# Local attention: the remainder of the queries and keys by a product with minus the identity, written by ACT

## The chip, the cores and the metric

The kernel runs on all 8 cores of one Trainium2 chip. Each core computes one of the 8 batch elements, 1024 tokens of 128 features, with no traffic between the cores. The time is the device time of the slowest core in microseconds (us), as the median of several runs.

## The reference

Four residual layers follow each other: linear attention, a feed-forward network, local attention, a second feed-forward network. The change lies in the third. Cut to what matters:

```python
def _L1_attn_ref(x, Wqkv, bqkv, Wgate, bgate, Wout, bout, pos_bias, offsets):
    qkv = x @ Wqkv.T + bqkv
    q, k, v = jnp.split(qkv, 3, axis=-1)          # 16 heads of 8 features
    K_all = k[:, :, idx_c, :]                     # keys at 68 distances, up to 192 back
    V_all = v[:, :, idx_c, :]
    scores = jnp.einsum('bhnd,bhnod->bhno', q, K_all) * scale + pos_bias.T[None, :, None, :]
    scores = jnp.where(valid[None, None], scores, -jnp.inf)
    alpha = jax.nn.softmax(scores, axis=-1)
    out = jnp.einsum('bhno,bhnod->bhnd', alpha, V_all)
    gate = jax.nn.sigmoid(x @ Wgate.T + bgate)
    return flat * gate @ Wout.T + bout
```

## The kernel before, in words

All of a core's data stay in on-chip memory. The tokens are handled in two halves of 512 (c = 0, 1). To keep float32 accuracy with the faster float32r products, a number is split into an upper part, rounded to float32r, and the remainder; `three` (line 89) forms a product of two split factors in three matmuls.

For local attention the 16 heads are taken in four groups g of four, each head in 32 rows of a 128-row block. In these 32 rows the 8 features stand three times, so that one product sums up upper times upper, upper times remainder and remainder times upper. So one third of the rows of a block has to hold the remainder of the query (or the key), and the others the value itself. A **cat** step makes such a block of 128 x 512, for queries or keys (`which` = QUERY or KEY) of one half and one group, 16 blocks in all:

- PE forms x times the weights in a bank by three 128x512 matmuls (`wa_pe`, "cat", lines 91 to 93).
- ACT writes into `upper`, by an Identity with a scale column and a bias column, the rounded value in the rows that are to hold the remainder, and zero in the rest (line 1200). `upper` has two buffers.
- DVE writes the block, bank + bias - upper, to `kcat` or `qcat` (line 1239), and signals `cat_ready`.

The bank belongs to a ring of three banks (3, 4, 5), in which cat, v, gate and prob steps take turns by their order in the program (`ring_bank`, `ring_free`); a step waits until the step three places ahead of it in the ring has been taken out of its bank. The first four cats have banks of their own (`EARLY_BANKS`).

What follows a cat: for one pair (c, g), a **turn** n of eight, SP copies the query block to `q_apart` (line 997) and the key block to `k_apart` (line 1010), four transfers each, spread to block-diagonal form. In eight **top** steps of a turn PE multiplies `q_apart` by `kcat` (line 1108) and DVE takes the largest score of each query with the bias (line 1268). **negate** and **spread** bring minus the largest to POOL (line 1044), **place** by PE into bank 7 (line 1118), and **settle** by DVE into spare rows of `qcat` (line 1288). A **prob** step lets PE add up the bias and the scores in a ring bank (lines 1134, 1141), and ACT takes exp of it (line 1218). **weigh** multiplies by v, **collect**, **back** and **project_out** finish. **fill** are matmuls whose results nobody reads (line 1060), put ahead of some steps.

The order of the steps is one list for all engines. Each engine walks through it and issues its part of each step, so every queue is in order. In `attention_order` each step has a time written by hand, and the list is sorted by it; the tail and the turn (transposition) of the first feed-forward's second half lie among the attention steps. The first four cats ("early": keys and queries of groups 0 and 1 in half 0) are hung on steps of the first feed-forward instead: two on its last hidden blocks, two behind its down projection OUT (32 matmuls of 128x128, lines 752 and 754). Before OUT comes `clear`, in which POOL clears buffers.

Of the kernel before, what the change touches and what calls it, by code (L numbers as in the profile page):

```python
# [15 lines left out]
F32R = mybir.dt.float32r  # L16
I32 = mybir.dt.int32
ALU = mybir.AluOpType
ACT = mybir.ActivationFunctionType

CORES = 8
P = 128
# [33 lines left out]
def f32(ap):  # L56
    return ap.bitcast(F32)
# [18 lines left out]
def span(c):  # L76
    return slice(c * CH, (c + 1) * CH)


def xspan(c):  # L80
    first = KB + c * (CH + KB)
    return slice(first, first + CH)
# [17 lines left out]
def build(nc, a, out, table):  # L100
    with ExitStack() as ctx:
        def sem(name):
            return ctx.enter_context(nc.semaphore(name))

        def sb(name, shape, dt=F32):
            return ctx.enter_context(nc.sbuf_tensor(name, shape, dt))
# [6 lines left out]
        ps = ctx.enter_context(nc.psum_tensor("ps", [P, 8, CH], F32))  # L113


        ident, turned = sb("ident", [P, P]), sb("turned", [P, P], F32R)
# [24 lines left out]
        bqk, bqk_low, low = sb("bqk", [P, 2, NG]), sb("bqk_low", [P, 2, NG]), sb("low", [P, 2])  # L141
# [52 lines left out]
        upper = place("upper", 20 * K, 2, CH, dt=F32R)  # L194
# [6 lines left out]
        rden1 = sb("rden1", [P, TC * 4, 2, 1])  # L201
        ot = xn[:, TC:NT, :].rearrange("p t d -> p (t d)")[:, 0:CH]
# [39 lines left out]
        proj_mm, upper_ready, cat_ready = sem("proj_mm"), sem("upper_ready"), sem("cat_ready")  # L242
        v_mm, v_ready, gate_mm, gate_ready = (sem(s) for s in ("v_mm", "v_ready", "gate_mm", "gate_ready"))
# [563 lines left out]
        QUERY, KEY = 0, 1  # L807
# [33 lines left out]
        EARLY_CATS = [("cat", 0, which, g) for g in range(2) for which in (KEY, QUERY)]  # L841

        def attention_order():
# [5 lines left out]
            def at(time, *step):  # L849
                timed.append((time, len(timed), step))  # L850
            for c, g, time in ((0, 2, -0.5), (0, 3, 0.0), (1, 0, 0.46), (1, 1, 0.66), (1, 2, 1.0), (1, 3, 1.2)):
                at(time, "cat", c, KEY, g)
                at(time + 0.08, "cat", c, QUERY, g)
# [34 lines left out]
        def feed_forward(i, others):  # L888
# [12 lines left out]
            **{(HIDDEN, 1, 2, o + 2): [cat] for o, cat in enumerate(EARLY_CATS[:2])},  # L901
            (OUT, 1): EARLY_CATS[2:] + [("clear", 1)]})

# [34 lines left out]
        def ring_bank(step):  # L938
            return EARLY_BANKS[RING_AT[step]] if step in EARLY_CATS else SCORES + RING_AT[step] % 3

# [122 lines left out]
        def wa_pe(pe, step):  # L1063
            what = step[0]
            if what == "cat":

                _, c, which, g = step
                if CAT_AT[step] == 0:
# [4 lines left out]
                      (xt_hi[:, xspan(c)], xt_lo[:, xspan(c)])).then_inc(proj_mm, 1)  # L1073
            elif what == "v":
# [115 lines left out]
        def wa_act(act, step):  # L1190
            what = step[0]
            if what == "cat":
# [5 lines left out]
                if n >= 2:  # L1198
                    act.wait_ge(cat_ready, n - 1)
                nc.scalar.activation(upper[:, n % 2, :], ps[:, ring_bank(step), :], ACT.Identity,  # L1200
                                     bias=bqk_low[:, which, g:g + 1], scale=low[:, which:which + 1]).then_inc(upper_ready, 1)
            elif what == "gate":
# [25 lines left out]
        def wa_dve(dve, step):  # L1228
# [5 lines left out]
            if what == "cat":  # L1234

                _, c, which, g = step
                n = CAT_AT[step]
                dve.wait_ge(upper_ready, n + 1)
                nc.vector.scalar_tensor_tensor(out=(qcat, kcat)[which][:, g, span(c)], in0=ps[:, ring_bank(step), :],
                                               scalar=bqk[:, which, g:g + 1], in1=f32(upper[:, n % 2, :]),  # L1240
                                               op0=ALU.add, op1=ALU.subtract).then_inc(cat_ready, 1)
            elif what == "v":
# [81 lines left out]
        with nc.Block() as block:  # L1324
# [48 lines left out]
            def _(pool):  # L1373
# [8 lines left out]
                nc.gpsimd.memset(f32(rden_parts), 0.0).then_inc(pool_set, 1)  # L1382
                pool.dma_start(headsel, a["headsel"].rearrange("p (f c) -> p f c", f=NF)).then_inc(headsel_in, 16)
# [136 lines left out]
```

## Time and profile before

| | us |
|---|---|
| median of 3 runs | 336.33 (336.22 to 337.34) |
| the profiled execution | 336.98 |
| its span on the slowest core (core 6) | 335.1 |
| spans of the eight cores | 330.6, 332.4, 333.2, 331.0, 331.6, 333.2, 335.1, 331.9 |
| mean granted TensorE clock of the cores | 0.979 to 0.988 |

| engine | busy us | share of the span | instructions |
|---|---|---|---|
| PE (matmul) | 292.8 | 87% | 1975 |
| PEld (weight load, beside PE) | 234.0 | 70% | 1975 |
| DVE (VectorE) | 204.9 | 61% | 703 |
| ACT (ScalarE) | 157.6 | 47% | 250 |
| POOL (GpSimd) | 80.4 | 24% | 78 |

The chain that ended last goes through PE for 48% of the span, DVE 21%, "issue" (waits for nothing that the profile shows) 9%, transfers 8%, ACT 6%, POOL 5%. The cat steps lie between 138 and 216 us. Times in rows are microseconds from the span's start, on core 6.

How to read the rows: a row of the instructions in order has its start, its length, the engine, the line, the operation, what it writes and reads, its shape, how many were merged (x3), and in brackets how long the engine had been idle before and what ended that. A row of the chain of waits has start, length and what the chain goes through there; SPq is SP's queue of transfer issues, a DMA row runs from an issue to its landing. In the rows every cat's three products stand as L91, L92, L93.

### The profile page before, as it was taken

To read this page: it belongs to the slowest core of one execution; us is meant where nothing else is said; L and a number is where in the kernel's file an instruction comes from. 1 tells how busy PE (TensorE), PEld (TensorE's weight loads), DVE (VectorE), ACT (ScalarE), POOL (GpSimd) and SP (SyncE) were. 2 spreads that over 40 slices of the span, in tenths; PEclk is the share of its full clock that TensorE was granted. 3 is DMA by queue.
4 is the path that set the end of the run, shared out by engine and by line. 5 is a ranking of instruction groups with operands and counts; after the bars stand their busy time and mean duration, and the time that the engine had idled before them with its cause. 6 is when DMAs were issued, how large, how long until landed. Compare 5 with 4: busy or idle time off the path is not lost.

```text
span 335.1 us, 5412 instructions; the slowest of 8 cores (330.6 to 335.1 us)
## 1 busy us (share of the span) xinstructions
PE 292.8 (87%) x1975; PEld 234.0 (70%) x1975; DVE 204.9 (61%) x703; ACT 157.6 (47%) x250; POOL 80.4 (24%) x78
## 2 busy tenths in 40 slices
PE   0899998999899999898885989899978888989991
PEld 0389975799677878686763867788856566767881
DVE  1730011659979668667895657778737637585854
ACT  1455236420266766811262446524424648657850
POOL 2197400051411101522217020423024600110101
PEclk9999999999999999999999899999979999999997
DMA  5899900000000000033213034612970000000011
GB/s 144 211 256 273 215 11 2 2 2 0 0 2 1 2 0 0 2 53 73 34 23 70 3 65 87 127 31 27 234 175 0 2 2 0 0 3 1 0 33 31
DMA packets 41043, 18.41 MB, mean 55 GB/s; under 512 B 28868, under 2 KB 37944, under 8 KB 41016
## 3 DMA queue, kind: packets, MB, share of 16 engines
q1 hardware_dynamic: 36520, 10.90, 16.5%
q0 software_dynamic: 4208, 6.51, 7.5%
q10 hardware_dynamic: 288, 0.65, 0.8%
q8 instruction: 16, 0.26, 0.3%
q14 instruction: 11, 0.09, 0.1%
HBM read 12.88 MB, written 0.58 MB: 40 GB/s over the span
## 4 chain that ended last, share of the span: by engine, by line
PE 48%; DVE 21%; issue 9%; DMA 8%; ACT 6%; POOL 5%; SPq 2%; POOLq 0%; ACTq 0%; DVEq 0%
PE ps L438 4%; PE ps L91 4%; DMA bias_k_lo<-bias_by_distance 4%; PE ps L1160 3%; DVE stats L261 3%; PE ps L93 3%; PE ps L92 3%; PE ps L717 3%; PE ps L718 3%; PE ps L1134 2%; PE ps L537 2%; DMA dist<-in_dist 2%; POOL rstd L280 2%; DVE ps L1268 2%; PE ps L1108 2%
## 5 line engine op out<-in xcount | busy, mean ns | idle before, releaser
L280 POOL TENSOR_TENSOR rstd<-rstd,minus_half 128x4 f32<-128x4 f32 x18 | 19.0, 1054 | 145.4 <-DVE rstd L267 145.4
L717 PE MATMUL ps<-hid_hi,h 128*128 128x512 f32 x128 | 51.1, 400 | 0.6 <-DVE hid_lo L804 0.4
L1268 DVE CUSTOM_DVE_ANT_0 ps<-ps,bias_q 128x224 f32<-128x224 f32 (+6 forms) x128 | 43.9, 398 | 12.6 <-PE ps L1108 12.1
L718 PE MATMUL ps<-hid_lo,h 128*128 128x512 f32 x128 | 50.7, 396 | 0.0
L1218 ACT ACTIVATE prob<-ps 128x512 f32<-128x512 f32 (+2 forms) x46 | 24.6, 540 | 32.7 <-PE ps L1141 32.3
L779 ACT ACTIVATE hid_hi<-ps,ff_scale 128x512 fp32r<-128x512 f32 x32 | 22.3, 697 | 16.5 <-PE ps L718 16.5
L1141 PEld LDWEIGHTS ps<-qcat,k_apart 128*128 128x128 f32 x152 | 24.8, 192 | 7.0 <-issue 2.2
L717 PEld LDWEIGHTS ps<-hid_hi,h 128*128 128x128 f32 x128 | 24.2, 189 | 7.5 <-DVE hid_lo L804 1.1
L804 DVE TENSOR_TENSOR hid_lo<-gelu,hid_hi 128x512 fp32r<-128x512 f32 x32 | 21.5, 690 | 12.2 <-ACT gelu L783 12.2
L1044 POOL TENSOR_TENSOR spread<-negpair,own_query 128x1024 fp32r<-128x1024 f32 x8 | 15.3, 1910 | 54.9 <-DVE negpair L1280 54.9
L718 PEld LDWEIGHTS ps<-hid_lo,h 128*128 128x128 f32 x128 | 24.1, 188 | 5.5
L1141 PE MATMUL ps<-qcat,k_apart 128*128 128x256 f32 (+3 forms) x152 | 26.5, 277 | 1.2 <-DVE qcat L1288 0.6
L1108 PE MATMUL ps<-kcat,q_apart 128*128 128x224 f32 (+6 forms) x128 | 24.8, 283 | 2.6 <-DMA q_apart<-qcat 2.5
L1108 PEld LDWEIGHTS ps<-kcat,q_apart 128*128 128x128 f32 x128 | 21.2, 194 | 6.9 <-issue 2.4
L1200 ACT ACTIVATE upper<-ps,bqk_low,low 128x512 fp32r<-128x512 f32 x16 | 12.4, 778 | 24.0 <-PE ps L93 23.9
L783 ACT ACTIVATE gelu<-ps,ff_scale 128x512 f32<-128x512 f32 x32 | 22.3, 696 | 2.1 <-DVE hid_lo L804 2.0
L794 DVE SCALAR_TENSOR_TENSOR full<-ps,ff_scale,gated 128x512 f32<-128x512 f32 x16 | 12.0, 750 | 14.3 <-ACT gated L768 13.6
L1060 PE MATMUL ps<-wqk_hi 128*128 128x512 f32 x54 | 18.3, 440 | 2.4 <-DVE z L1318 2.3
L1134 PE MATMUL ps<-bias_k_hi,turned 128*128 128x512 f32 (+1 forms) x46 | 18.7, 407 | 1.8 <-DVE prob L1298 1.6
L1218 ACT ACTIVATE prob<-prob 128x512 f32<-128x512 f32 x18 | 11.2, 629 | 16.4 <-DVE prob L1298 16.4
L1268 DVE DVE_READ_ACCUMULATOR2_ANT top<- 128x1 f32 x128 | 18.0, 140 | 0.1
L1134 PE MATMUL ps<-bias_k_lo,turned 128*128 128x512 f32 (+1 forms) x46 | 17.4, 379 | 0.0
(170 smaller groups left out, 656.5 us busy)
## 6 DMA issues: line engine op xcount, KB each, us to landing
h<-in_L_h1t POOLq DMA_DIRECT2D x2, 1024.0 KB, 11.9
h<-in_L_h2t POOLq DMA_DIRECT2D x2, 1024.0 KB, 12.6
q_apart<-qcat SPq DMA_DIRECT2D x32, 64.0 KB, 2.3
k_apart<-kcat SPq DMA_DIRECT2D x16, 88.0 KB, 4.3
bias_k_lo_raw<-bias_by_distance SPq DMA_DIRECT2D x2, 512.0 KB, 15.8
k_apart<-kcat SPq DMA_DIRECT2D x16, 64.0 KB, 2.1
x<-in_x SPq DMA_DIRECT2D x2, 256.0 KB, 6.7
wk_raw<-in_L_WK ACTq DMA_DIRECT2D x1, 512.0 KB, 9.0
```

Source lines behind the costliest of these rows:

```text
L280: nc.gpsimd.tensor_tensor(rstd[:, cols], rstd[:, cols], minus_half[:, :], ALU.pow).then_inc(rstd_ready, 1)
L717: pe.matmul(ps[:, bank, :], w[:, k, o * P:(o + 1) * P], hid_hi[i][src][:, k, :], start=(k == 0), stop=False)
L718: return pe.matmul(ps[:, bank, :], w[:, k, o * P:(o + 1) * P], hid_lo[i][src][:, k, :], start=False, stop=(k == NB - 1))
L779: nc.scalar.activation(hid_hi[i][layer % 2][:, o, :], ps[:, bank, :], ACT.Gelu, scale=scale[:, 1 + layer, o:o + 1]).then_inc(s.gelu_hi, 1)
L783: nc.scalar.activation(gelu[i][:, n % 2, :], ps[:, bank, :], ACT.Gelu, scale=scale[:, 1 + layer, o:o + 1]).then_inc(s.gelu_full, 1)
L804: nc.vector.tensor_tensor(hid_lo[i][layer % 2][:, o, :], gelu[i][:, n % 2, :], f32(hid_hi[i][layer % 2][:, o, :]), ALU.subtract).then_inc( ...
L1060: pe.matmul(ps[:, bank, :], wqk_hi[:, 0, 0, :], wqk_hi[:, 1, :, :].rearrange("p g n -> p (g n)"), start=True, stop=True)
L1108: mm = pe.matmul(ps[:, k % 3, s * QWIN:s * QWIN + cols], q_apart[n % 2][:, 2 * u + s, :], kcat[:, g, lo:lo + cols], start=True, stop=True)
L1134: pe.matmul(both, turned[:, :], bias[:, pair:pair + 1, 0:wide].broadcast_to([P, 2, wide]), start=(k == 0), stop=False, skip_group_check=True)
L1141: mm = pe.matmul(o[:, part], k_apart[n % 4][:, p % 2, j - base // KB, :], qcat[:, TURNS[n][1], c * CH + queries.start:c * CH + queries.sto ...
L1218: nc.scalar.activation(prob[:, k % SLOTS, cols], scores, ACT.Exp).then_inc(prob_ready, 1)
L1268: nc.vector.tensor_tensor_reduce(out=o, in0=o, in1=backwards(bias_q[:, g, 0:cols]), scale=1.0, scalar=-FAR, op0=ALU.add, op1=ALU.max, accu ...
```

## The change

Steps **less** are added, one for each cat. PE multiplies `upper` by a matrix `minus_one` (minus the identity, float32r) and adds the product to the bank that holds the cat, which turns its rows into the remainder where upper isn't zero. ACT then writes the bank with the bias to `kcat` or `qcat`; DVE no longer takes part. `cat_ready` is now signalled by ACT, and the buffers of `upper` come free with the product (`less_mm`). POOL makes `minus_one` from `ident` near the program's start, ahead of nine of its loads. In the attention's order a less stands 0.05 behind its cat; the early ones are put by hand.

```diff
@@ build
+        minus_one = sb("minus_one", [P, P], F32R)
+        EARLY_LESS = [("less",) + cat[1:] for cat in EARLY_CATS]
@@ attention_order
             for c, g, time in ((0, 2, -0.5), (0, 3, 0.0), (1, 0, 0.46), (1, 1, 0.66), (1, 2, 1.0), (1, 3, 1.2)):
-                at(time, "cat", c, KEY, g)
-                at(time + 0.08, "cat", c, QUERY, g)
+                for which, begin in ((KEY, time), (QUERY, time + 0.08)):
+                    at(begin, "cat", c, which, g)
+                    at(begin + 0.05, "less", c, which, g)
@@ the steps of the first feed-forward
-            **{(HIDDEN, 1, 2, o + 2): [cat] for o, cat in enumerate(EARLY_CATS[:2])},
-            (OUT, 1): EARLY_CATS[2:] + [("clear", 1)]})
+            (HIDDEN, 1, 2, 2): EARLY_CATS[:1], (HIDDEN, 1, 2, 3): EARLY_CATS[1:2] + EARLY_LESS[:1],
+            (OUT, 1): EARLY_LESS[1:2] + EARLY_CATS[2:] + [("clear", 1)] + EARLY_LESS[2:]})
@@ wa_pe
+            elif what == "less":
+                cat = ("cat",) + step[1:]
+                n = CAT_AT[cat]
+                if n == 0:
+                    pe.wait_ge(minus_one_set, 1)
+                pe.wait_ge(upper_ready, n + 1)
+                pe.matmul(ps[:, ring_bank(cat), :], minus_one[:, :], upper[:, n % 2, :], start=False, stop=True,
+                          skip_group_check=True).then_inc(less_mm, 1)
@@ wa_act
                 if n >= 2:
-                    act.wait_ge(cat_ready, n - 1)
+                    act.wait_ge(less_mm, n - 1)
                 nc.scalar.activation(upper[:, n % 2, :], ps[:, ring_bank(step), :], ACT.Identity,
                                      bias=bqk_low[:, which, g:g + 1], scale=low[:, which:which + 1]).then_inc(upper_ready, 1)
+            elif what == "less":
+                cat = ("cat",) + step[1:]
+                _, c, which, g = cat
+                act.wait_ge(less_mm, CAT_AT[cat] + 1)
+                nc.scalar.activation((qcat, kcat)[which][:, g, span(c)], ps[:, ring_bank(cat), :], ACT.Identity,
+                                     bias=bqk[:, which, g:g + 1]).then_inc(cat_ready, 1)
@@ wa_dve
-            if what == "cat":
-                _, c, which, g = step
-                n = CAT_AT[step]
-                dve.wait_ge(upper_ready, n + 1)
-                nc.vector.scalar_tensor_tensor(out=(qcat, kcat)[which][:, g, span(c)], in0=ps[:, ring_bank(step), :],
-                                               scalar=bqk[:, which, g:g + 1], in1=f32(upper[:, n % 2, :]),
-                                               op0=ALU.add, op1=ALU.subtract).then_inc(cat_ready, 1)
@@ gpsimd, behind the clearing of rden_parts
+                pool.wait_ge(ident_in, 16)
+                nc.gpsimd.tensor_scalar(minus_one[:, :], ident[:, :], -1.0, None, ALU.mult).then_inc(minus_one_set, 1)
                 pool.dma_start(headsel, a["headsel"].rearrange("p (f c) -> p f c", f=NF)).then_inc(headsel_in, 16)
```

The change renumbers lines: the products of line 1060 are at 1064 after it, tops 1108 at 1121, placing 1118 at 1131, the scores' 1134 and 1141 at 1147 and 1154, upper 1200 at 1213, exp 1218 at 1237, OUT's 752 and 754 at 754 and 756. The new product is line 1085, ACT's write line 1219.

PE behind the first feed-forward's down projection, up to the first top of turn 0; before:

```order
L754 MATMUL ps<-w,hid_lo_88 128x128
L91 MATMUL ps<-xt_hi,wqk_hi 128x512 [waits xt_ready]
L92 MATMUL ps<-xt_lo,wqk_hi 128x512
L93 MATMUL ps<-xt_hi,wqk_lo 128x512
L91 MATMUL ps<-xt_hi,wqk_hi 128x512 [waits xt_ready]
L92 MATMUL ps<-xt_lo,wqk_hi 128x512
L93 MATMUL ps<-xt_hi,wqk_lo 128x512
L1060 MATMUL ps<-wqk_hi 128x512 [waits cat_ready]
L1060 MATMUL ps<-wqk_hi 128x512 x5
L1108 MATMUL ps<-kcat,q_apart_49 128x32 [waits q_apart_in0]
```

The same place now:

```order
L756 MATMUL ps<-w,hid_lo_88 128x128
L1085 MATMUL ps<-upper,minus_one 128x512 [waits upper_ready]
L91 MATMUL ps<-xt_hi,wqk_hi 128x512 [waits xt_ready]
L92 MATMUL ps<-xt_lo,wqk_hi 128x512
L93 MATMUL ps<-xt_hi,wqk_lo 128x512
L91 MATMUL ps<-xt_hi,wqk_hi 128x512 [waits xt_ready]
L92 MATMUL ps<-xt_lo,wqk_hi 128x512
L93 MATMUL ps<-xt_hi,wqk_lo 128x512
L1085 MATMUL ps<-upper,minus_one 128x512 [waits upper_ready] x2
L1064 MATMUL ps<-wqk_hi 128x512 [waits cat_ready]
L1064 MATMUL ps<-wqk_hi 128x512 x5
L1121 MATMUL ps<-kcat,q_apart_49 128x32 [waits q_apart_in0]
```

The product for the first query block (Q, group 0) stands behind all of OUT; those of the third and fourth cat stand right behind these cats' own products, ahead of the fills and tops. The product for the first key block stands ahead of OUT.

ACT over the same place and up to the first exponentials; before:

```order
L1200 ACTIVATE upper<-ps,bqk_low,low 128x512 [waits proj_mm]
L1200 ACTIVATE upper<-ps,bqk_low,low 128x512 [waits cat_ready,proj_mm] x4
L1205 ACT_TABLE_LOAD
L1205 ACTIVATE gate_t<-ps,bg 128x512 [waits gate_mm]
L1200 ACTIVATE upper<-ps,bqk_low,low 128x512 [waits cat_ready,proj_mm]
L1218 ACT_TABLE_LOAD
L1218 ACTIVATE prob<-ps 128x512 [waits probs_mm] x2
L1200 ACTIVATE upper<-ps,bqk_low,low 128x512 [waits cat_ready,proj_mm]
```

Now, from the cat of the keys of group 3 on:

```order
L1213 ACTIVATE upper<-ps,bqk_low,low 128x512 [waits less_mm,proj_mm]
L1237 ACT_TABLE_LOAD
L1237 ACTIVATE prob<-ps 128x512 [waits probs_mm]
L1219 ACTIVATE kcat<-ps,bqk 128x512 [waits less_mm]
L1237 ACTIVATE prob<-ps 128x512 [waits probs_mm]
L1213 ACTIVATE upper<-ps,bqk_low,low 128x512 [waits less_mm,proj_mm]
L1237 ACTIVATE prob<-ps 128x512 [waits probs_mm]
L1219 ACTIVATE qcat<-ps,bqk 128x512 [waits less_mm]
```

The write of the key block of group 3 stands behind the table load and the first exponential, and the cat of the queries of group 3, which uses the same bank, waits for it.

PE around the keys' cat of half 1, group 3, in turn 5, now (before, the row of line 1085 wasn't there, and the rest stood in the same order):

```order
L91 MATMUL ps<-xt_hi,wqk_hi 128x512 [waits cat_ready,xt_ready]
L92 MATMUL ps<-xt_lo,wqk_hi 128x512
L93 MATMUL ps<-xt_hi,wqk_lo 128x512
L1121 MATMUL ps<-kcat,q_apart_50 128x224 [waits top_taken]
L1121 MATMUL ps<-kcat,q_apart_50 128x224
L1085 MATMUL ps<-upper,minus_one 128x512 [waits upper_ready]
L1147 MATMUL ps<-bias_k_hi,turned 128x512 [waits prob_ready]
```

Between a cat and its less there is only one top here, two matmuls.

## Rows read from the trace of the kernel before

**Rows 1.** The chain of waits, 138 to 222 us.

```profile
161.83 3.47 DMA q_apart<-qcat
...
178.96 3.13 POOL xn L375 x4
...
190.71 0.76 DVE qcat L1239
```

**Rows 2.** PE's instructions in order of time, from OUT's end to the first top.

```profile
144.67 0.45 PE L91 MATMUL ps<-xt_hi,wqk_hi 128*128 128x512 f32 x1
...
145.19 0.39 PE L93 MATMUL ps<-xt_hi,wqk_lo 128*128 128x512 f32 x1
...
147.65 0.41 PE L1108 MATMUL ps<-kcat,q_apart 128*128 128x32 f32 x2
```

**Rows 3.** ACT in order of time, at the third and fourth cat.

```profile
145.62 1.48 ACT L1200 ACTIVATE upper<-ps,bqk_low,low 128x512 fp32r<-128x512 f32 x2 [3.03 <-PE ps L93]
```

**Rows 4.** SP's queue in order of time, the query block of turn 0.

```profile
143.41 2.71 SPq L997 DMA_DIRECT2D q_apart<-qcat  x4
```

**Rows 5.** DVE in order of time, its first top.

```profile
148.32 0.24 DVE L1268 CUSTOM_DVE_ANT_0 ps<-ps,bias_q 128x32 f32<-128x32 f32 x1
```

**Rows 6.** PE in order of time, the queries' cat of group 2 and behind it.

```profile
157.84 0.40 PE L93 MATMUL ps<-xt_hi,wqk_lo 128*128 128x512 f32 x1
158.07 0.22 PE L91 MATMUL ps<-wvg_hi,xt_hi 128*128 128x128 f32 x1
...
159.87 0.40 PE L91 MATMUL ps<-xt_hi,wvg_hi 128*128 128x512 f32 x1
```

**Rows 7.** ACT in order of time, turns 2 to 5.

```profile
169.10 1.09 ACT L1218 ACTIVATE prob<-ps 128x512 f32<-128x512 f32 x2
...
188.27 0.78 ACT L1200 ACTIVATE upper<-ps,bqk_low,low 128x512 fp32r<-128x512 f32 x1 [0.71 <-PE ps L93]
...
201.85 0.69 ACT L1205 ACTIVATE gate_t<-ps,bg 128x512 f32<-128x512 f32 x1 [0.69 <-PE ps L93]
...
205.23 0.60 ACT L1218 ACTIVATE prob<-ps 128x512 f32<-128x512 f32 x1 [0.16 <-PE ps L1141]
```

**Rows 8.** PE in order of time, turns 2 to 5.

```profile
168.72 0.47 PE L91 MATMUL ps<-xt_hi,wqk_hi 128*128 128x512 f32 x1
...
169.94 0.38 PE L1108 MATMUL ps<-kcat,q_apart 128*128 128x224 f32 x2
...
188.97 0.42 PE L91 MATMUL ps<-xt_hi,wqk_hi 128*128 128x512 f32 x1
...
197.24 0.45 PE L1108 MATMUL ps<-kcat,q_apart 128*128 128x224 f32 x2 [1.59 <-DMA q_apart<-qcat]
...
206.04 0.48 PE L91 MATMUL ps<-xt_hi,wqk_hi 128*128 128x512 f32 x1
```

**Rows 9.** DVE in order of time, the sixth top of turn 2.

```profile
172.59 0.39 DVE L1268 CUSTOM_DVE_ANT_0 ps<-ps,bias_q 128x224 f32<-128x224 f32 x1
```

**Rows 10.** ACT in order of time, at the last two cats.

```profile
210.97 0.78 ACT L1200 ACTIVATE upper<-ps,bqk_low,low 128x512 fp32r<-128x512 f32 x1
...
215.56 0.60 ACT L1218 ACTIVATE prob<-ps 128x512 f32<-128x512 f32 x1 [1.49 <-PE ps L1141]
```

**Rows 11.** PE in order of time, behind the last cat.

```profile
215.58 0.40 PE L1134 MATMUL ps<-bias_k_hi,turned 128*128 128x512 f32 x1
...
217.83 0.63 PE L1169 MATMUL ps<-ident,xn 128*128 128x128 f32 x4 [1.17 <-DVE qcat L1288]
```

**Rows 12.** POOL and ACT in order of time, near the program's start.

```profile
22.92 1.71 POOL L1392 TENSOR_SCALAR wqk_lo_raw<-wqk_lo_raw 128x512 f32<-128x512 f32 x1
...
25.75 1.04 ACT L564 CAST wqk_hi<-wqk_lo_raw 128x1024 fp32r<-128x1024 f32 x1
```

**Rows 13.** A stretch of two us: length, PE busy (instructions), granted clock, DMA, GB/s.

```profile
184.00:186.00 2.00, 1.90 (x6) 0.55 0.00 0
```

**Rows 14.** The chain of waits, 217 to 280 us.

```profile
232.00 11.91 DMA bias_k_lo<-bias_by_distance
```

More of the change, by code:

```diff
@@ L242, in build @@
         proj_mm, upper_ready, cat_ready = sem("proj_mm"), sem("upper_ready"), sem("cat_ready")
+        minus_one_set, less_mm = sem("minus_one_set"), sem("less_mm")
         v_mm, v_ready, gate_mm, gate_ready = (sem(s) for s in ("v_mm", "v_ready", "gate_mm", "gate_ready"))
@@ L1233, in wa_dve @@
                     nc.vector.memset(vhalf[KB * a2:KB * (a2 + 1), :, :, 2 * HD + a2:2 * HD + a2 + 1], 1.0).then_inc(v_fixed, 1)
-            if what == "cat":
-                _, c, which, g = step
-                n = CAT_AT[step]
-                dve.wait_ge(upper_ready, n + 1)
-                nc.vector.scalar_tensor_tensor(out=(qcat, kcat)[which][:, g, span(c)], in0=ps[:, ring_bank(step), :],
-                                               scalar=bqk[:, which, g:g + 1], in1=f32(upper[:, n % 2, :]),
-                                               op0=ALU.add, op1=ALU.subtract).then_inc(cat_ready, 1)
-            elif what == "v":
+            if what == "v":
                 _, c, b = step
```

## The prediction

> **What bounds the kernel now.** I read the per-core spans and clocks first (the table above has them): the cores lie close together, so one core stands for all. Then the chain of waits between 138 and 222 us, where all sixteen cat steps lie: DVE, ACT, SP's transfers, POOL and PE take turns on it, and no engine bounds the stretch alone. Then the instructions of each engine in order of time. Three things are to be seen. Many links are a query block: it ends the wait for a transfer that PE needs before the tops of a turn (the transfer at 161.83 and the block at 190.71 in [rows 1]). Where DVE is on the chain, it is mostly with its own tops and tails, not with the subtraction of 0.75 us that is taken away. And PE, which gets more work, seldom waits long. Below, K and Q with group numbers are the cat steps; a difference of up to 0.3% (1.0 us) I call no change, since a measurement here can tell no less.
>
> **What one cat costs, before and after.** Before: the third product's start to ACT's start 0.43 (145.19 to 145.62, [rows 2, 3]), ACT's upper 0.78, DVE's subtraction 0.76 [rows 1]: with small gaps 2.0 us. After: the same up to upper, then a product with minus the identity (PE's pitch is 0.23, 157.84 to 158.07 in [rows 6]), 0.43 until ACT starts, and ACT's write. The trace has that form of write: one bias column, no scale column, 512 wide, 0.69 us in [rows 7]. Its bounds are 0.60 (no column, half of the pair at 169.10 and a little more) and 0.78 (both columns). I take 0.69. So a cat without any waiting becomes 0.4 us longer, and takes 0.23 of PE and 0.69 of ACT in place of 0.75 of DVE. On two in-order queues the places decide more than the durations.
>
> A rule of the Trainium skill speaks against the change: "ScalarE: Activation LUTs", Rules for kernel authors, wants additions on VectorE and not on ScalarE. By the rows the two engines differ by 0.07 us in ACT's favour, so I give the rule no term.
>
> **First stretch, to the tops of turn 2: +3.8 us.** The first product with minus the identity (K0) stands ahead of the down projection: +0.23 on PE. The second (Q0) stands behind its 32 products, so it starts at 144.67 + 0.23 = 144.90 [rows 2]. ACT writes the block from 145.33 to 146.02, and SP issues at 146.06 what it issued at 143.41 [rows 4]. Before, the transfer had landed when PE took the first top at 147.65 [rows 2], 4.24 later; now that is 150.30, and with the 0.41 of the products DVE starts at 150.7 in place of 148.32 [rows 5]. That is +2.4, though DVE has two subtractions less to do: it has nothing else to begin. DVE's tops then run back to back up to spread 0, so place 0 moves by as much. K2's product stands on PE right behind: +0.23. For Q2 the product stands behind the first v window and a top, 158.07 to 159.87 [rows 6]. From the third product's start to SP it was 0.43 + 0.78 + 0.76 and gaps, 2.02; it is 0.23 + 1.80 + 0.43 + 0.69 + 0.04 = 3.19: +1.17. Sum 2.4 + 0.23 + 1.17 = 3.8.
>
> **Turn 2 and the tail: -0.6.** Here DVE is the chain until POOL's normalization at 178.96 [rows 1], and it loses two subtractions, 1.3 us of pace. But Q3 takes K3's bank. K3 is now freed by a write that stands on ACT behind the first exponential: 169.10 + 0.49 + 0.69 = 170.28, so PE starts Q3 at 170.40 in place of 168.72 [rows 7, 8]. The top behind it moves from 169.94 to 171.62, and DVE can take it at 172.02 in place of 172.59 [rows 9]: only 0.57 is won.
>
> **Turn 4: +1.0.** K0's product waits for upper, 188.27 + 0.78 = 189.05; it ends at 189.38, and Q0 starts with a restart gap 0.48 later than at 188.97 [rows 7, 8]. From upper's end to SP it was 0.78 and is 0.07 + 0.43 + 0.15 (the exponential ahead of the write) + 0.69 = 1.34. PE waits 1.59 there for that transfer (197.24 in [rows 8]), so 0.45 + 0.56 = 1.0 shows in full.
>
> **Turn 5: +2.1.** Here PE is nearly full. Q1's product is ahead of the gate and its table loads: +0.23. Q2 takes K2's bank, freed at 205.23 + 0.23 + 0.49 + 0.69 = 206.64: Q2 starts at 206.72 in place of 206.04 [rows 7, 8], +0.45 beyond the 0.23. Q2's own product: +0.29. K3's product comes up on PE just when ACT's upper starts (210.97, [rows 10]), so PE waits 0.8 and works 0.23, with the gap +1.1. Q3's product +0.23, and the probability step behind it needs Q3's bank: the write is 215.56 + 0.49 + 0.69 = 216.74, PE goes on at 216.81 in place of 215.58 [rows 10, 11], +1.0 more. In return the 1.17 that PE waits for DVE's settle before 217.83 [rows 11] go, since DVE arrives earlier and PE later. 0.23 + 0.45 + 0.29 + 1.1 + 0.23 + 1.0 - 1.17 = 2.1.
>
> **Costed at nothing.** Minus the identity is made on POOL from ident, a quarter of POOL's 3.13 for four such operations [rows 1], 0.78. It delays the scaling of wqk from 22.92 + 1.71 = 24.63 to 25.41, and ACT's copy that needs it starts at 25.75 [rows 12]; with that cover gone it costs at most 0.78. POOL's nine loads behind it come 0.78 later, needed tens of us on. Behind 217.83 all work follows PE's order and moves as a whole.
>
> **Sum.** 3.8 - 0.6 + 1.0 + 2.1 = +6.3. The profiled execution took 336.98, its span 335.1 and 1.9 around it, 0.65 above the median of 336.33. I expect 343.3 for such an execution and 342.6 for the median.
>
> The Trainium skill, "TensorE: Matmul & The Clock Gate", Back-to-back issue gap, gives some 131 ns for each 512-wide product in a sustained stream; with eight such products on the path the sum would be an estimated 0.8 us lower. The rows show 0.23, and the 0.23 stands.
>
> **Bounds.** Product: 0.23 in a stream, 0.41 where it restarts after a wait. Write: 0.60 to 0.78, five on the path, -0.45 to +0.45. The transfer of turn 2 took 3.47 from its last issue to its landing [rows 1], the longest of its kind. If it lands sooner, the tops of turn 1 on DVE take over; they move by 2.9 (2.4 and two products), so 0.9 of the 3.8 would not show. A lost wait may have been counted twice in turn 5: -1.
>
> **Rivals.** *Less waiting than I count* (chance 0.24): the short landing, the fast write and half of turn 5's new waits hold: 6.3 - 0.9 - 0.45 - 1.4 = +3.5, 339.9. For it speaks that my clock of turn 5 goes through eight in-order meetings; against, that the first stretch alone has 3.8.
>
> *Clock* (0.14): PE's longer waits at 150, 168 and 198 make the granted clock fall once more. After the idle stretch up to 184.10 it was 0.55 [rows 13]; four us at that level do the work of 2.2, so one more fall costs 1.8: 344.4. Against it: the 1.59 of wait at 197.24 brought none.
>
> *Given back by the late bias* (0.07): this one ends not slower. Its transfer is on the chain for 11.91 us at 232 [rows 14], beside the weights of the last feed-forward that POOL issues. These waits sit on the same PE stream, but w1 to w3 hang on spread 4, before turn 5's new waits. If thereby the rows of the bias find the queues free and the transfer takes less than 5.6 us, the 6.3 are covered; from there on it is faster. I price it at 6.0 given back, 336.6. Against it: h1 and h2, the larger loads, move with the tops.
>
> *Relief alone* (0.05): the tops' start is set by DVE after all, the products hide in PE's waits, and only the 0.6 and the 1.17 are left: 334.6. It decides if SP's first issue is not later than 143.8. The order of PE's queue speaks against it.
>
> *The change doesn't do what it says* (0.02): a product that adds to a closed bank would be no saving if DVE's instruction remained; the order has none, so this only stands for surprises, 336.3.
>
> **How the numbers follow.** The forecast, 341 to 344, has 0.48. The range takes in the first two rivals, 338.5 to 345.0; the last three, 0.14, are outside. Faster 0.05, no change 0.09 (the late bias and the surprises), slower 0.86, the forecast and the first two rivals.
>
> **What would show it.** Right: SP's first query transfer starts near 146, PE's first top near 150.3, DVE idle before it; the top of turn 2 near 169.1, that of turn 4 near 201.5; in turn 5 a PE wait on ACT ahead of K3's product and ahead of the probability step behind Q3's; none on DVE's settle; 16 ACT writes of 0.69. Wrong: a first top before 149, or a stretch behind 224 us that is shorter than before by over 2 us. An offset near 4 at place 0 already would mean that I missed a wait in front.

## The result, and the profile after

The changed kernel takes 341.65 us (median of four executions), beside 336.27 for the kernel before on the same chip: ratio 1.0122, 95% interval 1.0067 to 1.0177. The forecast was 342.6 with a range of 338.5 to 345.0. One of the four executions, 351.35, was in a slower state that the kernel before shows at times too, with one die at a lower clock, so all ratios and all times from here on, the table's too, leave such executions out. The other three took 342.57, 340.73 and 339.29, with the median at 340.73, 4.5 above the kernel before; the ratio makes it 4.1, with an interval of 2.3 to 6.0. The profiled execution is the one of 342.57, with a span of 340.8 on the slowest core.

The longest waits of PE (core 2, 140 to 226 us) say where it now stands still: what it waits for, in total, how often, the longest.

```profile
PE ps L1121 <- DMA q_apart<-qcat: 2.7, 3, 1.1
PE ps L1131 <- POOL spread L1048: 2.6, 2, 1.6
PE ps L1085 <- ACT upper L1213: 1.5, 4, 0.7
PE ps L91 <- ACT kcat L1219: 1.4, 2, 1.1
PE ps L390 <- POOL xn L377: 0.9, 2, 0.4
PE ps L1147 <- ACT qcat L1219: 0.8, 1, 0.8
```

Three of the six are new kinds: for the upper part ahead of a product (L1085), and twice for ScalarE's write that frees a bank (L91, L1147). The wait of 1.17 for DVE's settle [rows 11] is gone.

PE, ACT, SP and DVE in order of time, where the first transfer is made. This answers to [rows 2 to 5]:

```profile
146.86 0.28 PE L756 MATMUL ps<-w,hid_lo 128*128 128x128 f32 x1
146.97 0.44 PE L1085 MATMUL ps<-upper,minus_one 128*128 128x512 f32 x1
...
148.99 0.50 PE L1085 MATMUL ps<-upper,minus_one 128*128 128x512 f32 x1 [0.17 <-ACT upper L1213]
149.69 0.50 PE L1085 MATMUL ps<-upper,minus_one 128*128 128x512 f32 x1 [0.20 <-ACT upper L1213]
...
152.40 0.41 PE L1121 MATMUL ps<-kcat,q_apart 128*128 128x32 f32 x2 [0.85 <-DMA q_apart<-qcat]
```

```profile
147.46 0.69 ACT L1219 ACTIVATE qcat<-ps,bqk 128x512 fp32r<-128x512 f32 x1 [2.21 <-PE ps L1085]
```

```profile
148.17 5.41 SPq L1001 DMA_DIRECT2D q_apart<-qcat  x8
```

```profile
152.84 0.20 DVE L1279 CUSTOM_DVE_ANT_0 ps<-ps,bias_q 128x32 f32<-128x32 f32 x1 [5.61 <-PE ps L1121]
```

The product of the first queries (146.97) stands behind the last product of OUT, ACT waits 2.21 for it, SP issues as soon as the write is done (148.17), and the first top starts 4.23 later. DVE, relieved of its work, waits 5.61.

Turn 5 on PE, and below it the two writes of ACT that it waits for. This answers to [rows 8, 10, 11]:

```profile
211.62 0.47 PE L91 MATMUL ps<-xt_hi,wqk_hi 128*128 128x512 f32 x1 [0.20 <-ACT kcat L1219]
...
217.81 0.50 PE L1085 MATMUL ps<-upper,minus_one 128*128 128x512 f32 x1 [0.66 <-ACT upper L1213]
...
222.26 0.40 PE L1085 MATMUL ps<-upper,minus_one 128*128 128x512 f32 x1
...
223.69 0.50 PE L1147 MATMUL ps<-bias_k_hi,turned 128*128 128x512 f32 x1 [0.81 <-ACT qcat L1219]
```

```profile
210.79 0.68 ACT L1219 ACTIVATE kcat<-ps,bqk 128x512 fp32r<-128x512 f32 x1
...
222.96 0.68 ACT L1219 ACTIVATE qcat<-ps,bqk 128x512 fp32r<-128x512 f32 x1
```

**Marks.** Totals scatter by 1 to 2 us or more, so I also compare marks: the time from the start of the first keys' (K0's) products on PE to an instruction, read in the order of time on every core, and the median of the eight. The columns are SP's first query transfer, place 0, the first top of turn 2, places 2 and 3, back 0, and PE's last instruction; then the median time, and the ratio to the kernel before on the same chip. The runs used several chips, on which the kernel before took 336.18 to 337.70, so times of different rows are compared by their ratios.

| kernel | SP 0 | place 0 | top, turn 2 | place 2 | place 3 | back 0 | last | us | ratio |
|---|---|---|---|---|---|---|---|---|---|
| before | 4.65 | 17.14 | 26.62 | 45.38 | 61.52 | 79.06 | 186.44 | 336.27 | 1 |
| the change | 7.34 | 19.62 | 29.80 | 48.08 | 64.46 | 83.86 | 191.86 | 340.73 | 1.0122 |
| e1 Q0 inside OUT | 5.55 | 18.54 | 28.75 | 47.03 | 63.16 | 82.56 | 189.81 | 341.57 | 1.0119 |
| e2 and Q2 sooner | 5.55 | 18.54 | 28.55 | 47.19 | 63.02 | 82.43 | 190.37 | 342.02 | 1.0120 |
| e3 first four by DVE | 4.66 | 17.14 | 27.31 | 45.58 | 62.04 | 81.45 | 189.13 | 339.60 | 1.0047 |
| e4 first four by ACT | 7.34 | 19.62 | 29.19 | 47.98 | 63.75 | 81.30 | 189.74 | 338.56 | 1.0027 |
| e7 before, 16 products | 4.89 | 18.08 | 28.08 | 47.07 | 63.79 | 81.78 | 189.68 | 339.45 | 1.0069 |
| e8 no products | 5.02 | 17.30 | 26.81 | 45.08 | 61.09 | 78.89 | 186.47 | 336.39 | 0.9990 |
| e9 last four by DVE | 7.34 | 19.63 | 30.15 | 48.41 | 64.67 | 82.22 | 189.59 | 339.17 | 1.0028 |
| e10 products later | 7.34 | 19.62 | 29.81 | 48.10 | 63.80 | 83.43 | 191.61 | 340.76 | 1.0115 |
| e11 before, 32 products | 5.12 | 18.99 | 29.10 | 48.33 | 65.19 | 84.11 | 193.01 | 341.73 | 1.0182 |
| e12 before, fills | 4.65 | 17.13 | 26.85 | 47.58 | 62.43 | 79.96 | 188.41 | 338.35 | 1.0001 |
| e13 before, fills apart | 4.65 | 17.14 | 26.79 | 45.56 | 59.71 | 77.26 | 185.37 | 335.38 | 0.9966 |
| e14 change, fills | 7.34 | 19.62 | 29.82 | 48.10 | 63.20 | 82.61 | 190.72 | 340.32 | 1.0094 |

### The profile page after: what moved, and what is told of

Read it like the earlier page. It is cut to its first block, busy times and chain, and to the rows that moved or that the text cites. A ratio compares the mean times of both kernels' runs of the same rounds, so it can differ in the third digit from the quotient of the medians.

```text
span 340.8 us, 5446 instructions; the slowest of 8 cores (335.6 to 340.8 us)
## 1 busy us (share of the span) xinstructions
PE 297.4 (87%) x1991; PEld 236.8 (69%) x1991; DVE 195.0 (57%) x687; ACT 167.3 (49%) x266; POOL 80.8 (24%) x79
## 4 chain that ended last, share of the span: by engine, by line
PE 53%; DVE 19%; issue 9%; ACT 7%; POOL 6%; DMA 4%; SPq 1%; POOLq 0%; ACTq 0%; DVEq 0%
PE ps L1173 4%; PE ps L440 4%; PE ps L91 4%; PE ps L92 3%; PE ps L93 3%; PE ps L1147 3%; DVE stats L263 3%; PE ps L719 3%; PE ps L720 3%; DMA dist<-in_dist 3%; PE ps L1121 3%; PE ps L1154 3%; PE ps L539 2%; DVE ps L1279 2%; POOL rstd L282 2%
## 5 line engine op out<-in xcount | busy, mean ns | idle before, releaser
L1147 PE MATMUL ps<-bias_k_hi,turned 128*128 128x512 f32 (+1 forms) x46 | 18.8, 409 | 2.5 <-DVE prob L1309 1.5
L1064 PE MATMUL ps<-wqk_hi 128*128 128x512 f32 x54 | 17.0, 410 | 1.4 <-DVE z L1329 1.4
L576 ACT ACTIVATE q<-ps 128x512 f32<-128x512 f32 x16 | 9.6, 602 | 16.1 <-PE ps L93 15.8
```

Of the source, the lines that this page charges most:

```text
L1064: pe.matmul(ps[:, bank, :], wqk_hi[:, 0, 0, :], wqk_hi[:, 1, :, :].rearrange("p g n -> p (g n)"), start=True, stop=True)
L1147: pe.matmul(both, turned[:, :], bias[:, pair:pair + 1, 0:wide].broadcast_to([P, 2, wide]), start=(k == 0), stop=False, skip_group_check=True)
```

## The experiments

The theory at this point: the loss comes from where products and writes stand in in-order queues. Its rivals: the sixteen products as plain work of PE, the added work of ACT, the clock.

**e1: the first queries' product inside OUT.**

```
                 (in OUT's loop over its blocks k)
+                if i == 0 and c == 1 and k == 1:
+                    the product for EARLY_LESS[1]
```

> Only the product of the first queries (Q0) is moved: from behind the last products of OUT to behind the second of OUT's four blocks. Marks are times after the start of the first keys' products on TensorE, median of eight cores; changed kernel: query transfer on SP at 7.34, place 0 at 19.62, back 0 at 83.86; kernel before: 4.65, 17.14, 79.06. If the place in TensorE's queue is what costs (my theory), the transfer starts about 1.9 sooner (5.4) and place 0 by as much (17.7), and the time falls to about 339.8. If the sixteen added products themselves, or ScalarE's added work, are the cost, nothing moves by more than 0.4 and the time stays at 341.6.

The transfer moved nearly as expected (5.55), by 1.79, but place 0 only by 1.08. Behind OUT, PE has the cats K1 and Q1 with products of their own and two short waits for upper. In the whole change they hid behind the transfer, for which PE still waited 0.85 (core 2); once the transfer is sooner they are the limit, and PE takes the first top without a wait. The mark at back 0 gained 1.3. The time missed what I expected (341.57, not 339.8), and its ratio, 1.0083 to 1.0156, shows nothing of the gain; the last section says why 1 us is hard to see there.

**e2: the third queries' product too.**

```
-                    at(begin + 0.05, "less", c, which, g)
+                    at(begin + (0.01 if (c, which, g) == (0, QUERY, 2) else 0.05), "less", c, which, g)
```

> As the run before, and the product of the third queries (Q2) stands ahead of the first v window and the top behind it. My theory: the transfer for turn 2 starts 1.1 to 1.4 sooner against its place 0, so that the first top of turn 2, 29.80 in the changed kernel and 26.62 in the one before, comes at 26.6 to 27.2, and the time is about 338.8 (what is left is the work between turns 4 and 5). If the added work is the cost: 341.6 again.

A miss. SP issues the transfer of turn 2 4.69 behind place 0 in place of the 5.35 of e1 (3.97 in the kernel before), but the first top comes 10.01 behind place 0 in place of 10.21. PE's row at that top in e1, and the rows at the moved product and at the top in e2 (core 4 in both):

```profile
166.68 0.92 PE L1125 MATMUL ps<-kcat,q_apart 128*128 128x32 f32 x6 [1.07 <-DMA q_apart<-qcat]
```

```profile
160.53 0.50 PE L1089 MATMUL ps<-upper,minus_one 128*128 128x512 f32 x1 [0.87 <-ACT upper L1217]
...
167.11 0.56 PE L1125 MATMUL ps<-kcat,q_apart 128*128 128x32 f32 x4
```

PE now stands 0.87 for the upper part, with the v windows behind it. The wait of 1.07 for the transfer ahead of the top is gone (three other cores still wait 0.12 to 0.40), and the top is hardly earlier: the moved product only exchanged one wait of PE for another of nearly the same length. Place 2 came no sooner (47.19 beside 47.03).

**e7 and e8: the two kinds of added work, each by itself.** e7 adds to the kernel before:

```
+                pe.matmul(into, zeros[:, :], parts[0], start=False, stop=True).then_inc(proj_mm, 1)
```

and e8 takes from the changed one:

```
-                pe.wait_ge(upper_ready, n + 1)
-                pe.matmul(ps[:, ring_bank(cat), :], minus_one[:, :], upper[:, n % 2, :], start=False, stop=True,
-                          skip_group_check=True).then_inc(less_mm, 1)
...
-                act.wait_ge(less_mm, CAT_AT[cat] + 1)
+                act.wait_ge(proj_mm, CAT_AT[cat] + 1)
```

e8 thus leaves the remainder out: what it writes still holds the upper part, and only its time counts.

> The kernel before, its remainder formed by VectorE as it was, with a fourth product in each of its 16 cats: a stationary tile of zeros, 512 columns, which adds nothing and waits for nothing. It gives TensorE the 16 products of the change without their waits and places. My theory: two of them (0.46) lie ahead of the first transfer, a few more in the stretches where TensorE waits for nothing: 337.3 to 338.5. The rival (TensorE's own added work is the loss): 16 times 0.23 = 3.7 and the clock with it, 340.0 to 341.7.

> The changed kernel without the 16 products and their waits; ScalarE writes each bank with the bias as in the change, right behind the upper part (so the remainder is not formed: the upper part is left in what is written). My theory: ScalarE's added writes alone cost little: the transfer at about 5.3 (one write of 0.69 more ahead of it than before), place 0 at 17.8, turn 5 near the kernel before; time 336.0 to 337.5. If ScalarE's added work is the cost (16 times 0.69 on its queue, a ring bank held behind an exponential), the loss stays: 339 or more.

e8's time came as expected (place 0 0.5 sooner): with ScalarE's sixteen writes and VectorE relieved of all sixteen subtractions it is that of the kernel before, ratio 0.9963 to 1.0017. So ACT's writes and the relief of DVE together come to nothing that can be measured. The marks show small parts of both signs: +0.16 at place 0, -0.46 from there to place 2, +0.26 in turn 5. Each alone was not run. e7 missed: the products cost more than I expected, 2.7 at back 0 and 2.3 in time by the ratio, with no wait ahead of them. In the trace of e7 (core 2), PE waits for none of them (busy time, mean ns of one, idle time before them):

```profile
L1079 PE MATMUL ps<-xt_hi,zeros 128*128 128x512 f32 x16 | 6.8, 423 | 0.0
```

**e11: twice as many.**

```
+                pe.matmul(into, zeros[:, :], parts[0], start=False, stop=False)
                 pe.matmul(into, zeros[:, :], parts[0], start=False, stop=True).then_inc(proj_mm, 1)
```

> The kernel before with two products with zeros for each cat, 32 in all. One each moved place 0 by 0.94, back 0 by 2.7 and the time by 2.4 (339.45 beside 337.03). If TensorE is the bound nearly everywhere, the marks move by twice as much: place 0 at 19.0, back 0 at 84.3, time 341.5 to 342.5. If it is a threshold (a wait that a first product ate up, or the clock): less than twice for place 0, and the total anywhere from 339.5 to 345.

Place 0 moved by 0.91 more after 0.94, back 0 by 2.33 after 2.72, and the median time is 341.73, as expected. So it is no threshold: the second sixteen cost nearly what the first did. A 512-wide product costs 0.15 to 0.17 there on average, which fits the 0.23 of its pitch where PE is the limit and nothing in a wait.

**e3 and e4: the change in two halves.** Each cat has its own way, with a semaphore for each writer; e3 has `not (c == 0 and g < 2)`, e4 the opposite:

```
+        def by_product(cat):
+            _, c, which, g = cat
+            return c == 0 and g < 2
```

> The remainder of the first four cats (K0, Q0, K1, Q1) is formed by VectorE as before the change, of the other twelve by the product and ScalarE. Marks after the start of the first keys' products. If the first stretch pays because its products stand on the way to the first tops: transfer at 4.65, place 0 at 17.1, and back 0, 83.86 with the whole change, at 81.4; what is left to the kernel before (79.06) is turns 2 to 5. Time 339.0 to 339.8. If the loss is one of the whole (clock, or contention): place 0 stays over 18 or back 0 over 83.

> The other part of the change alone: the first four cats by product and ScalarE, the other twelve by VectorE. If the parts add up: place 0 at 19.6 as with the whole change, and from place 0 on every stretch as in the kernel before, so back 0 at 81.6 and time 338.2 to 338.9. If the twelve later ones are free, it takes as long as the whole change, 341.6.

Both came within 0.3 at back 0. The first four cats cost 2.24 there (e4), the twelve others 2.39 (e3), together 4.63 of the 4.80 of the whole change: the two prices add up nearly, and little is left for an effect of the whole.

**e9: the last four cats by DVE**, with `not (c == 1 and g >= 2)` in the same place.

> The change but for the last four cats (keys and queries 2 and 3 of the second chunk, all in turn 5), which VectorE writes as before. Place 3 to back 0 takes 19.40 with the change, 17.54 in the kernel before, 17.97 in the kernel before with 16 products that wait for nothing. If the waits for ScalarE's upper part and for its write are what turn 5 pays (about 1.4 of 1.86): 17.5 to 17.8 here and a time of about 339.9. If ScalarE's queue or VectorE elsewhere is: 19 or more.

Place 3 to back 0 takes 17.55, as before the change (17.54), and PE waits for the settle again (core 2):

```profile
218.80 0.63 PE L1199 MATMUL ps<-ident,xn 128*128 128x128 f32 x4 [1.17 <-DVE qcat L1330]
```

Turn 5's 1.86 is thus all of these four cats. The products alone cost 0.45 there (e7: 17.99), the longer way through ACT alone 0.26 (e8: 17.80), and some 1.2 arises only where both meet. The time, 339.17, came 0.7 below what I expected.

**e10: turn 5's products one step later.**

```
-                    at(begin + 0.05, "less", c, which, g)
+                    at(begin + (0.08 if c == 1 and g >= 2 else 0.05), "less", c, which, g)
```

> The changed kernel with the last four products one step of the order later each. In turn 5 TensorE now waits 0.66 for the upper part ahead of K3's product, and 0.20 and 0.81 for ring banks that ScalarE writes late. Later products end the first wait and make the other two longer. My theory says that the chain upper part, product, write through the same two queues is what counts: place 3 to back 0 stays within 0.5 of 19.4, 341.6 in all. If it is only the wait for the upper part: 18.4 to 18.7 and 340.6.

19.63 in place of 19.40. The wait for upper is gone, and that for the bank of K2 has grown from 0.20 to 1.12 (core 2):

```profile
210.55 0.47 PE L91 MATMUL ps<-xt_hi,wqk_hi 128*128 128x512 f32 x1 [1.12 <-ACT kcat L1219]
...
221.92 0.50 PE L1147 MATMUL ps<-bias_k_hi,turned 128*128 128x512 f32 x1 [0.81 <-ACT qcat L1219]
```

PE pays for the round trip either ahead of the product or at the next user of the bank.

**e12, e13 and e14: the clock.** Behind place 2 the kernels differed by what the clock did, so I filled PE's idle time ahead of it. e12 and e13 change the kernel before; e12 has its second part ahead of place 2 in bank 7 (`FILL_PLACE = {0: 3, 2: 5, ...}`), e13 right behind the transposes in bank 6. e14 is the changed kernel with e13's lines and 3 for 9.

```
                 bank_free(pe, step)
+                if step == ("turn", WA, 1):
+                    fill(pe, TR, 9)
                 turn_pe(pe, *step[1:])
+                if step == ("turn", WA, 1):
+                    pe.wait_ge(ffs[0].z_ready, NC)
+                    fill(pe, PV, 6)
```

> The kernel before, with products of no use in TensorE's wait ahead of place 2: nine ahead of the four transposes of chunk 1 and five ahead of place 2's wait for the spread. In the kernel before TensorE works 1.4 of 4 us there, its granted clock is 0.63 in 182 to 184 and 0.50 in 184 to 188, and place 2 to place 3 takes 15.9 (15.0 on those cores of the changed kernel that kept 1.00 there). If that idle time is what lets the clock fall, the clock stays at 1.00, the stretch takes 14.5 to 15.0 and the time is 335.0 to 336.0; so part of the change's products would be paid back by a clock that falls less. If the clock falls all the same, the time is 336.3 or a little over.

> The kernel before with the products of no use put elsewhere: nine ahead of the transposes of chunk 1, where they put nothing off in the last run, and six right behind the transposes in a free bank (6) instead of ahead of place 2 in bank 7, where they waited for the lower part of chunk 1 and moved place 2 from 45.4 to 47.6. If TensorE's idle time ahead of place 2 is what the clock falls on: the clock is 1.00 through 184 to 190, place 2 at 45.4, place 3 at 60.0 to 60.4 (61.5 before), and the time 335.0 to 335.6 beside 336.3, the least of all kernels here. If the clock falls elsewhere instead (62 to 66 or 106 to 126, as on some cores): 336 to 337.

> The changed kernel with products of no use in TensorE's waits ahead of place 2, as in the run before the last: three ahead of the transposes (there is no room for nine, since the first tops of turn 2 come later here), six behind them in bank 6. Six of eight cores of the changed kernel had the clock at half for 1.7 to 3.4 lost microseconds behind place 2, and two did not (back 0 at 82.65). If the idle time ahead of place 2 is what it falls on: all cores as those two, back 0 at 82.3 to 82.7, 340.0 to 341.0 in all, 5 more than the kernel before with the same help (335.56); then the change's own cost is 5 or more, and what the two kernels differ by, 5.3, holds part of the clock's return. If the fills only delay: 342 or more.

e12 missed (338.35). It put place 2 off by 2.2: its second fills used the bank of the transposes, and so PE waited 1.40 for DVE's xt_lo ahead of them; and the clock fell all the same, on six cores around place 2 and on a seventh ahead of place 3. With these in a free bank, place 2 stays (e13, 45.56), place 3 comes 1.81 sooner than before (59.71), and the time is 335.38, ratio 0.9940 to 0.9991: the fastest kernel of the study. Stretches of 2 us (length, busy us of PE, PEld, DVE, ACT, POOL, granted clock, share and rate of the DMAs), core 2, first the kernel before:

```profile
180.00:182.00 2.00, 0.63 (x2) 0.28 (x2) 0.40 (x4) 0.27 (x1) 2.00 (x4) 1.00 0.47 101
182.00:184.00 2.00, 0.80 (x2) 0.32 (x2) 0.02 (x1) 0.59 (x1) 2.00 (x3) 0.63 0.14 30
184.00:186.00 2.00, 1.18 (x4) 1.02 (x4) 0.67 (x1) 0.00 (x0) 0.67 (x1) 0.50 0.00 0
186.00:188.00 2.00, 2.00 (x10) 1.81 (x9) 0.71 (x4) 0.25 (x1) 0.00 (x0) 0.50 0.01 4
188.00:190.00 2.00, 2.00 (x9) 1.62 (x9) 1.35 (x5) 0.89 (x2) 0.00 (x0) 0.66 0.00 0
```

and e13:

```profile
180.00:182.00 2.00, 1.44 (x8) 0.90 (x7) 0.00 (x0) 0.52 (x1) 2.00 (x3) 1.00 0.16 34
182.00:184.00 2.00, 1.75 (x9) 1.22 (x8) 0.69 (x1) 0.06 (x1) 0.94 (x1) 1.00 0.00 0
184.00:186.00 2.00, 2.00 (x13) 1.74 (x13) 1.75 (x9) 0.94 (x2) 0.00 (x0) 1.00 0.01 4
```

In the first, PE is busy for 0.63 and 0.80 of 2 us, and within the second of these stretches the clock falls to 1.2 GHz (0.50); in the other it is busy for 1.44 and 1.75, and the clock stays at 2.4 GHz. All eight cores of e13 and of e14 keep 1.00 from place 2 to back 0. e14 came nearly as expected: place 3 at 63.20, back 0 at 82.61 (82.2 to 82.8 on six cores, 83.4 and 83.9 on two that lost 1.7 near 32), 340.32 in all.

## Why the prediction came out as it did

The sum was +6.3; measured are +4.1 to +4.5 in time and +4.8 at back 0, so that the sum lies just above the interval of the time. On the slowest cores PE's last instruction stands at 193.5 in place of 188.8. Since the clock helped the two kernels by different amounts, each term stands here twice: as the profiles give it, and at equal clock, e14 less e13.

| step | predicted | after less before | e14 less e13 |
|---|---|---|---|
| to the tops of turn 2 | +3.8 | +3.18 | +3.03 |
| turn 2 and the tail, to place 2 | -0.6 | -0.48 | -0.49 |
| turn 4, to place 3 | +1.0 | +0.24 | +0.95 |
| turn 5, to back 0 | +2.1 | +1.86 | +1.86 |
| sum | +6.3 | +4.80 | +5.35 |

**First stretch.** The chain was right link by link: Q0's product behind OUT, the write of 0.69, SP, a first top 4.23 later (4.24 forecast), which moved by 2.69 against 2.65. Place 0 moved by 2.48 (2.4 forecast). For Q2, SP issued 5.4 behind place 0 and not 3.97 (+1.4, as forecast: 1.17 and K2's 0.23), but the top moved by only 0.7 more. It still waits for that transfer, on all eight cores (PE waits 0.97 to 1.40). What changed is the transfer's last part, here with PE's row behind it (core 2):

```profile
167.84 2.73 DMA q_apart<-qcat
```

```profile
170.62 0.91 PE L1121 MATMUL ps<-kcat,q_apart 128*128 128x32 f32 x6 [1.06 <-DMA q_apart<-qcat]
```

It took 2.73 in place of 3.47 [rows 1]. That bound stood in the prediction, and this term of the first stretch was too large by it: +3.18 in place of +3.8. The limit that I named behind it, DVE's tops of turn 1, was not reached; DVE was done with them 0.4 to 0.9 before the top. Why the transfer landed sooner, no run shows.

**Turn 2 and the tail.** Right in its links too. Q3's late start puts the top behind it from 4.62 to 6.31 behind the turn's first top (+1.69, forecast +1.68), DVE takes it at 6.73 in place of 7.25, and POOL's normalization starts 0.5 sooner.

**Turn 4: the step that failed is "shows in full".** I took PE's wait for the transfer as staying, so that a later issue would move the top and all behind it in full, at an equal clock. Neither held: place 3 moved by +0.24 against place 2, and the wait at the first top of turn 4, 0.84 to 1.69 before, is 0 to 0.10. The larger part is the clock. Before, the granted clock was 0.50 right through the start of this turn on all eight cores; the loss, one less the clock times the length, was 3.4 us on six of them and 1.7 on two. In the changed kernel it was 0 on two, 1.7 on five and 3.4 on one. Core 2 of the changed kernel, as above:

```profile
184.00:186.00 2.00, 1.71 (x12) 1.36 (x10) 0.83 (x8) 1.07 (x2) 2.00 (x3) 1.00 0.46 99
186.00:188.00 2.00, 0.66 (x2) 0.28 (x2) 0.09 (x1) 0.71 (x2) 2.00 (x3) 1.00 0.48 102
188.00:190.00 2.00, 1.11 (x6) 1.01 (x7) 0.77 (x2) 0.00 (x0) 0.74 (x1) 1.00 0.08 15
190.00:192.00 2.00, 2.00 (x9) 1.76 (x8) 1.40 (x9) 0.60 (x1) 0.00 (x0) 0.54 0.02 4
```

PE's tops of turn 2 come later against POOL's normalization: on core 2 PE's last work in a stream ends 3.2 ahead of place 2, 5.2 in the kernel before. That fills part of the idle time, and the fall is later and shorter; e13 shows that filling it keeps the clock up.

At equal clock the step is +0.95, near the forecast, but not by the path forecast. SP issues the first part of the transfer 1.03 later (6.82 behind place 2 in e14, 5.79 in e13; 1.0 forecast), the last of the four parts only 0.27 later, and the top moves by 0.6. PE's wait ahead of it, which I counted on, shrinks from a median of 1.15 to 0.05, as PE itself comes later (core 0 of e13 and of e14):

```profile
194.20 0.46 PE L1108 MATMUL ps<-kcat,q_apart 128*128 128x224 f32 x2 [0.85 <-DMA q_apart<-qcat]
```

```profile
197.43 0.38 PE L1121 MATMUL ps<-kcat,q_apart 128*128 128x224 f32 x2
```

The rest of the 0.95 arises between that top and place 3; that the number comes near 1.0 is in part luck. The rival on the clock named more waiting and one more fall, 1.8; here the sign was the other. Part of the return went again: four cores of the changed kernel lose 1.7 at 120 to 126 behind the start of K0's products (one core before, at 107 to 110).

**Turn 5.** The places were right and the sizes a little high: K2's write 0.20 (0.45 forecast), the wait ahead of K3's product 0.66 (0.8), Q3's bank 0.81 (1.0), the settle's 1.17 gone. e10 fits that these waits are one round trip: later products ended one and lengthened another.

**Work or waits?** The prediction laid weight on places. e7 and e11 show that sixteen products without any wait move back 0 by 2.7, more than half of 4.8, which I had not expected. It is not a share of the 4.8, as the limits differ: to place 0, where e7 pays 0.94, the change pays 2.48, with PE idle ahead of the first top; in turn 5 it is 0.45 against 1.86. In these two stretches, 4.3 of the 4.8, the places decide. The sum held some eight of the sixteen products at 0.23 each, about 1.8, and that work is real. The Trainium skill, "TensorE: Matmul & The Clock Gate", Back-to-back issue gap, has some 131 ns for such a product in a sustained stream. By that the sixteen would be an estimated 2.1. The streams here show 0.23 [rows 6], and e7 and e11 give 0.17 and 0.15 as means that hold those products that stand in waits; the measured 2.72 and 2.33 are above the estimate, so the trace's figure stands.

**The other rivals.** Relief alone falls: SP's first issue came 2.69 later, and the kernel is slower. The late bias gave nothing back: from back 0 to the last instruction the cores without a later fall take 107.20 to 107.25 with the change and 107.24 to 107.32 before; the medians, 107.75 and 107.30, differ by the later falls. Less waiting (+3.5, 339.9) was right in its short landing alone; the writes took 0.69, and turn 5's waits came nearly in full. The interval of the time, 2.3 to 6.0, even takes in 3.5 and not 6.3; back 0 at +4.8 and +5.35 at equal clock lie between the two, the second nearer to the sum. What stays open is how the later falls come about; no run was made for them.

## What to carry to other kernels

Before relieving an engine, measure what the relief can be worth by a run that leaves out the added product: here all sixteen subtractions gone from VectorE, with ScalarE's writes in their place, were worth nothing. Where a wait hides others, ask how far below the next limit lies: in e1 it was 0.8 us (PE's order under a transfer), and the fix returned 1.1 of 1.8. Where an instruction is moved ahead to end a wait, ask what it then waits for itself: in e2 it stood nearly as long as the wait that it took away. And look at the granted clock behind each long wait of PE: 15 products of no use in that wait gained 1.1 us by the ratio, and no version of the change gained anything.

## What the runs showed of the hardware

Fifteen useless 512-wide products ahead of place 2 kept the clock at 2.4 GHz and shortened the stretch behind it, place 2 to place 3, from 16.13 to 14.19 us (medians of the cores). The fall is not the same on every core of one execution: in the changed kernel cores 0 and 7 kept 1.00 there and the others not, with the same program, and back 0 differs mostly by that (82.6 and 83.8 to 85.0). A gain of 1 us upstream can thus be lost in a fall on the slowest core. Four cores of e1 had no fall and reached back 0 at 81.4 to 82.2, where cores 0 and 7 of the change had 82.6; but two others lost 3.4 and then 1.7 more, and the last instruction of the slowest stands at 193.51, as in the change (193.49). ScalarE's write with one bias column took 0.68 to 0.69, VectorE's subtraction 0.75.
